# Layer 3 of a graph network: transposes and first linears moved ahead of the odd group's second linear

## The diff under test

In layer 3 alone, the odd group's `edge_f2` moves from ahead of the pair's two `tfeat` and two `edge_f1` to behind them. Since `edge_f1` then no longer follows the wait that the odd `edge_f2` makes for ScalarE's second hidden group, within the loop the even `edge_f2` waits for both hidden groups (semaphore S one higher) and the odd one for none.

```diff
                 def edge_f2(i, u, d):
                     g, q = u + d, (u + d) % 2
-                    eng.wait_ge(e.S, i * 8 + (g + 1))
+                    if l != 2 or isinstance(i, int) or q == 0:
+                        eng.wait_ge(e.S, i * 8 + (g + 1 if l != 2 or isinstance(i, int) else g + 2))
                     eng.wait_ge(e.M, i * 8 + (g + 7))
...
                             edge_f2(i, u, 2)
                             edge_a(i, u)
-                            edge_f2(i, u + 1, 2)
+                            if l == 3:
+                                edge_f2(i, u + 1, 2)
                             tfeat(i, u, 6)
                             tfeat(i, u + 1, 6)
                             edge_f1(i, u, 4)
                             edge_f1(i, u + 1, 4)
+                            if l == 2:
+                                edge_f2(i, u + 1, 2)
                             edge_a(i, u + 1)
```

## The program it belongs to

```python
w = jax.nn.relu(edge_feature @ W_fc1) @ W_fc2          # first linear, hidden group, second linear
w0, w1, w2, w3, w4 = jnp.split(w, [64, 128, 160, 192], axis=-1)
xs = s[dst]; xv = v[dst]                                # gathered node features
out0a = w0 * xs
out0b = w3 * (jnp.einsum('emi,ei->em', xv, sh1) * INV_SQRT3)
out1a = (w1 * xs)[:, :, None] * sh1[:, None, :]
out1b = w2[:, :, None] * xv
out1c = w4[:, :, None] * (jnp.cross(xv, sh1[:, None, :]) * INV_SQRT2)
agg = jax.ops.segment_sum(tp, src, num_segments=N) / DENOM
```

## The kernel as it stood

| what | value |
|---|---|
| median of three runs | 5998.83 us |
| the profiled execution's own time / its span | 5991.33 / 5989.5 us |
| TensorE busy, share of the span | 4822.9 us, 81% |
| VectorE busy | 4638.0 us, 77% |
| GpSimd busy | 4110.4 us, 69% |
| ScalarE busy | 3745.9 us, 63% |
| accumulator adds (L1560), all four layers | 832 |
| matmul records of the second linear of layers 3 and 4 (L885) | 3360, 8 to a group |

### One profiled run, no edit

One profiled execution on the slowest core, in us unless ns is written; L12 is line 12 of the kernel. 1 busy time (PEld: TensorE's weight loads), 2 busy tenths in 40 slices (PEclk: granted clock), 3 DMA queues, 4 the chain that ended last, 5 costly groups with the idle time before them and its releaser, 6 DMA issues. The chain is left out here.

```text
span 5989.5 us, 143148 instructions
## 1 busy us (share of the span) xinstructions
PE 4822.9 (81%) x37273; PEld 4177.6 (70%) x37273; DVE 4638.0 (77%) x14217; ACT 3745.9 (63%) x13000; POOL 4110.4 (69%) x4263
## 2 busy tenths in 40 slices
PE   0078787777888888888889899999999778888886
PEld 0047777777777777777777688888888657777775
DVE  9947777777777777777776499999999569999996
ACT  0046666666665666666665477777777568888884
POOL 1677777777777777777777377777776247777772
PEclk9999999999998999999999799999999889999998
DMA  6432222222233222222233233232222223333322
GB/s 193 115 83 72 76 76 75 75 75 75 75 82 81 74 75 75 74 75 75 75 82 78 76 82 82 81 82 80 82 81 76 71 71 84 85 84 85 82 80 62
DMA packets 599937, 488.43 MB, mean 82 GB/s; under 512 B 308280, under 2 KB 526134, under 8 KB 599447
## 3 DMA queue, kind: packets, MB, share of 16 engines
q0 software_dynamic: 195056, 322.11, 19.6%
q1 hardware_dynamic: 366138, 137.90, 9.7%
q10 hardware_dynamic: 38637, 27.25, 1.5%
HBM read 410.81 MB, written 75.56 MB: 81 GB/s over the span
## 5 line engine op out<-in xcount | busy, mean ns | idle before, releaser
L896 PE MATMUL PS<-WK 128*128 128x123 f32 (+1 forms) x21632 | 2685.5, 283 | 236.0 <-ACT WK L1136 225.8
L896 PEld LDWEIGHTS PS<-WK 128*128 128x128 f32 (+1 forms) x21632 | 2563.4, 196 | 424.6 <-ACT WK L1136 317.8
L1136 ACT ACTIVATE WK<-WK 128x64 f32<-128x64 f32 x9984 | 2470.9, 336 | 308.3 <-DVE WK L1601 303.1
L657 POOL DMA_INDIRECT WK<-HT,WK x2080 | 2022.5, 972 | 809.8 <-issue 705.3
L657 POOL DMA_INDIRECT ACC<-HT,WK x832 | 799.1, 960 | 253.4 <-issue 242.7
L576 POOL DMA_INDIRECT TB<-WK x718 | 716.8, 998 | 245.0 <-issue 232.7
L1105 ACT ACTIVATE WK<-PS 100x512 f32<-100x512 f32 x420 | 246.6, 587 | 690.7 <-PE PS L863 684.1
L880 PE MATMUL PS<-F,WK 100*128 100x192 f32 x3360 | 659.0, 340 | 13.8 <-DVE WK L1619 7.0
L880 PEld LDWEIGHTS PS<-F,WK 100*128 100x128 f32 x3360 | 541.9, 192 | 73.8 <-DVE WK L1619 49.5
L885 PE MATMUL PS<-F,WK 64*128 64x224 f32 (+1 forms) x3360 | 413.2, 365 | 172.1 <-DVE WK L1619 137.7
L657 POOL DMA_INDIRECT WOA<-HT,WK x416 | 426.2, 1024 | 175.2 <-issue 118.9
(11 more groups left out here) (234 smaller groups left out, 6562.9 us busy)
## 6 DMA issues: line engine op xcount, KB each, us to landing
WK<-TA SPq DMA_DIRECT2D x638, 72.0 KB, 1.8
WK<-HT,WK POOLq DMA_INDIRECT x2080
WK<-TB SPq DMA_DIRECT2D x214, 144.0 KB, 2.2
WK<-in_ea SPq DMA_DIRECT2D x23, 612.0 KB
TA<-WK POOLq DMA_DIRECT2D x23, 612.0 KB, 7.4
ACC<-HT,WK POOLq DMA_INDIRECT x832
WK<-in_eb SPq DMA_DIRECT2D x400, 32.0 KB
HT<-WK ACTq DMA_DIRECT2D x153, 76.9 KB
```

What stands on the lines that cost most here:

```text
L657: eng.indirect_dma_start(out=GB[l][u % 4][:, t, :], out_offset=None, in_=HT[:, :], in_offset=bass.IndirectOffsetOnAxis(ap=idx[:, t, vc:vc ...
L896: m = eng.matmul(psA[q][0:ch, k * BN:(k + 1) * BN], ms[:, t, k * ch:(k + 1) * ch], OH[q][:, t, :], start=(t == 0), stop=(t == G - 1))
L1136: m = eng.activation(m4[:, t, 96 + vb * c:160 + vb * c], m4[:, t, 96:160] if l == 2 else TW[l][q][:, t, :], ACT.Copy, scale=tb[:, t, y1 + ...
```

## A guess before measuring

Layer 3's one-period ring (11.67 us a pair) was taken to bound the kernel, then a two-period ring (11.52). Gaining 0.15 to 0.16 us over 104 pairs, about 17 us, gave 5982 us, 8 in 10 between 5967 and 5996.

## On the chip

Run time stayed within half a per cent, down by 0.36%.

The kernel after takes 5972.44 us, the median of 11 runs (5964.63 to 5985.72), against 5994.01 us for the kernel before, timed again in 11 runs beside it. The ratio is 0.9964, with a 95% interval from 0.9955 to 0.9973: some 22 us faster, 16 to 27 by the interval. The profiled executions have spans of 5989.5 and 5964.6 us, 24.9 apart.

The account below looks back on a forecast made before the run.

Parts of the forecast that it names:

- The main cause: Layer 3's loop: the odd second linear's wait for VectorE's last message product, about 0.29 us a pair, goes.
- a ring of one period: Layer 3: odd aggregation, VectorE's odd messages, second linear, transposes, first linears, odd aggregation; 11.67 us, 2 us of it taken out.
- The added demand: Layer 3's even second linear needs both of ScalarE's hidden groups; should cost nothing, ScalarE being nearly 2 us ahead.
- The strongest way to a slower kernel: Even second linear waits for ScalarE's second hidden group: 0.2 us a pair, about 6020 us; slower by over 0.2%: chance 0.04.
- The second ring: Layer 3: two-period ring through ScalarE's scaled copies for the even aggregation, 23.04 us or 11.52 a pair, limiting the gain.
- The period of the kernel before: Layer 3's loop: a pair of groups takes 11.67 us, from 720 VectorE instructions as 30 pairs in 350 us.
- The removed wait: Odd second linear in layer 3 waiting for VectorE: about 0.29 us a pair; the whole wait, 30 us, as upper bound.

## Looking back

### Why the prediction was right

The prediction was 5982 us with a range from 5967 to 5996, and faster with a chance of 0.70. Measured were 5972.44 us, 21.6 less than the kernel before in the same comparison.

**The main cause held.** Layer 3 works on pairs of an even and an odd group of edges. In the old order TensorE's odd second linear waited for VectorE's last message product in every pair, and behind it stood transposes and first linears that needed nothing from that product. With the odd aggregation (the sum of the messages by node), which frees the one-hot buffer and for which VectorE's next odd group waited 0.83 us, they closed a ring of one period, 11.70 us over the loop. The new order lets that small work run during the wait: the wait (0.35 us a pair on average, from start to start) is gone, and the pair takes 11.50 us; in the profiled executions layer 3's loop is 21.6 us shorter. Three runs bear this out. The changed semaphore waits alone, in the old order, left the time where it was (5996.5 against 5997.96 us). The odd second linear moved only behind the transposes, and not behind the first linears, gave the whole gain (5972.07 us). Shortening ScalarE's scaled copies by a third in even groups did nothing in the old order (5994.83 us), as the ring through VectorE closes without them.

**The added demand cost nothing, as said.** That the even second linear waits for both of ScalarE's hidden groups (the activated first linears) was called harmless because ScalarE has them almost 2 us ahead; in the new order they are ready 1.40 us ahead, and from 4100 to 4350 us no second linear waits. The strongest way to a slower kernel, that this linear comes to wait, did not occur.

**The second ring held.** The prediction said that the wait would not come back whole, since the even aggregation starts only when ScalarE's scaled copies are done. It added up a ring over two periods: even aggregation, small products, odd aggregation, VectorE's next odd and even group, and ScalarE's copies for the even aggregation two pairs later, 23.04 us or 11.52 a pair. Measured are 11.50 over the whole loop and 11.47 within it, where two pairs take 22.95. TensorE's loss at the even aggregation rose from 0.23 to 0.37 us a pair, while 0.35 us at the odd second linear went: net some 0.2. With one third of the even groups' copies left out, in the new order, the kernel took 5934.94 us and the pair 11.13, with TensorE busy for all of a 350 us window. That the copies limit the new order is thereby shown. That their ring spans exactly two periods is read from the order of the waits. It is borne out by two laps added up from the timeline, 23.00 and 22.91 us, and by the rhythm of the losses: 0.78 us in one pair and nothing in the next in the new order, 0.60 and 0.19 with the second linear only behind the transposes, at the same 11.50 us a pair over the loop. No run tested it apart.

**Sizes were off.** The gain was put at 0.15 to 0.16 us a pair, 17 us over 104 pairs (by these figures it is 16); it was 0.21 and 21.6. Two terms were mis-sized, both to the same side. The period of the kernel before was taken as 11.67 us from VectorE's instruction count in one window, 720 records that were taken for exactly 30 pairs. A count is right only to a fraction of a pair at either edge; the first and last start of one line over the whole loop give 11.70, and 11.69 stands within it. The ring's length was put at 23.04 us over two periods, where 22.95 were measured. Its even aggregation was counted with the listed 3.65 us, where TensorE's next work starts 3.57 after it; the other legs came within some 0.1. Both errors are small beside a pair, and together about a third of the gain, as one subtracts two numbers that lie so close together. The removed wait, too, was read too small: 0.29 us a pair in listed idle time, 0.35 from start to start; it served only as a bound. Of the 9.6 us between 5982 and the measured time, the gain makes up only about half. The rest is that the forecast started from 5998.83 us, while the kernel before took 5994.01 in the later comparison.

### What to carry to other kernels

When an engine waits at one instruction and has independent work behind it, as TensorE did here, put as much of that work ahead as covers the wait; here 1 us of transposes did as much as 2 us of transposes and first linears (5972.07 and 5972.44 us). Before that, add up each ring of dependencies from start to start and divide by the periods that it spans: the gain is the distance to the next longest ring (11.70 to 11.50), not the wait that is removed (0.35). Then look at the engine that releases the remaining gap, even one that is not nearly full: ScalarE was busy for 266.51 of 350 us, and leaving out a third of its copies in even groups still took 38 us off.

### What had not been expected

The remaining wait does not fall on every pair. It alternates, 0.78 or 0.70 us lost in one pair and nothing in the next, and TensorE's waits for ScalarE's copies come 11 times in 250 us, some 22 pairs. And idle time that the listing shows is less than what is lost. A gap of 0.38 us from start to start had 0.32 in its row, as the listed lengths of TensorE's work overlap by up to 0.07 us. A gap of 0.19 had none, though 0.12 us lie between the listed end (4257.36 + 1.03) and the next start (4258.51).
